# Graph layer on one core: a fifth tile of a chunk is fetched row by row by SyncE and ScalarE

### What does this kernel compute?

```python
edge_index = jnp.stack([src, dst])
...
msg = jax.nn.relu(x[src] + edge_attr @ We + be)
aggr = jax.ops.segment_sum(msg, dst, num_segments=x.shape[0])
h = (1.0 + eps_gin) * x + aggr
h = jax.nn.relu(h @ W1 + b1) @ W2 + b2
h = jnp.where(h >= 0, h, NEG_SLOPE * h)
mu = jnp.mean(h, axis=-1, keepdims=True)
var = jnp.mean((h - mu) ** 2, axis=-1, keepdims=True)
return (h - mu) / jnp.sqrt(var + LN_EPS) * gamma + beta
...
x = _layernorm(x + _L0_gnn_ref(x, edge_index, edge_attr_32, ...), axis=-1)
```

### Which lines change?

Tile 6 of group 2 of a chunk's fourth turn (turn 3) is no longer gathered by GpSimd but fetched row by row in the chunks that have that turn and are not the first. Its source numbers are listed into job_nodes at group 4 of the chunk. SyncE issues rows 0 to 79 in groups 15 to 20, and ScalarE rows 80 to 127 in groups 15 to 18. The other four tiles are issued in other groups than before: SyncE's tile 4 in groups 4 to 14 (before 4 to 18), its tile 1 in 21 to 29 and 0 to 3 (before 19 to 29 and 0 to 3), ScalarE's tile 0 in 19 to 29 (before 16 to 29); ScalarE's tile 2 stays. job_rows has no memory of its own any more and lies on key_table, which is used only in the setup; ScalarE waits once for the stores that read key_table.

```diff
--- before.py
+++ after.py
@@ -80,12 +80,12 @@
 TABLES = [(FAR_FROM + j * P, 1, min(P, NFAR - j * P), TG - 1, j * P) for j in range(-(-NFAR // P))]
 TABLES += [(FAR_FROM + LATE, TURN, NLATE, TG - 2, NFAR)]
 NFAR_ALL = NFAR + NLATE
-DIRECT_Q = {0: 3, 1: 2, 2: 4, 4: 1}
+DIRECT_Q = {0: 3, 1: 2, 2: 4, 3: 2, 4: 1}
 DIRECT_TILE = TG - 2
 JOBS = sorted(DIRECT_Q)
-LISTED_AT = {4: 0, 2: 0, 1: 12, 0: 15}
-SP_JOBS = {4: list(range(4, 19)), 1: [*range(19, 30), *range(4)]}
-ACT_JOBS = {2: [1, 2, 3, 5, 6, 7, 8, 10, 11, 12, 13, 14], 0: list(range(16, 30))}
+LISTED_AT = {4: 0, 2: 0, 3: 4, 1: 12, 0: 15}
+SP_JOBS = {4: (0, P, range(4, 15)), 3: (0, 80, range(15, 21)), 1: (0, P, [*range(21, 30), *range(4)])}
+ACT_JOBS = {2: (0, P, [1, 2, 3, 5, 6, 7, 8, 10, 11, 12, 13, 14]), 3: (80, P, range(15, 19)), 0: (0, P, range(19, 30))}
 AT_ONCE = 4
 INDEX_AHEAD = 2
 assert P * CB == CLASS and CLASS & (CLASS - 1) == 0 and LAST <= CB and NLATE <= P and NFAR_ALL <= 512
@@ -171,7 +171,8 @@
 
         far_keys = nc.dram_tensor("far_keys", (NFAR_ALL, P), I32, kind="Internal").ap()
         job_nodes = sb("job_nodes", [len(JOBS), P], I32)
-        job_rows = sb("job_rows", [P, len(JOBS), D])
+        job_rows = key_table[:].rearrange("p j k -> p (j k)")[:, 0:len(JOBS) * D].bitcast(F32)
+        job_rows = job_rows.rearrange("p (j f) -> p j f", f=D)
         x_be = nc.dram_tensor("x_be", (N, D), F32, kind="Internal").ap()
 
         const = sb("const", [P, 3 + GWIN + NG + NCLASSES])
@@ -433,11 +434,12 @@
                 act.dma_start(job_nodes[JOBS.index(j):JOBS.index(j) + 1, :],
                               src[bass.ds(g, 1), :, DIRECT_TILE]).then_inc(nodes_loaded[j], 16)
 
-        def load_rows(eng, engine, j, nth, group, groups):
-
-            batches, at_job = P // AT_ONCE, JOBS.index(j)
-            first, end = (k * batches // groups * AT_ONCE for k in (group, group + 1))
-            if first == 0:
+        def load_rows(eng, engine, j, nth, at_group, rows_of):
+
+            low, high, groups = rows_of
+            batches, at_job, group = (high - low) // AT_ONCE, JOBS.index(j), list(groups).index(at_group)
+            first, end = (low + k * batches // len(groups) * AT_ONCE for k in (group, group + 1))
+            if group == 0:
                 eng.wait_ge(nodes_loaded[j], 16 * nth)
                 eng.sem_inc(job_begun, 1)
             _, nodes = nc.values_load_multi_w_load_instructions(
@@ -448,10 +450,10 @@
 
         def sp_jobs(sp, chunk, at_group):
 
-            for j, groups in SP_JOBS.items():
+            for j, rows_of in SP_JOBS.items():
                 nth = nth_tile(j, at_group, chunk)
-                if at_group in groups and not no_tile(j, nth):
-                    load_rows(sp, mybir.EngineType.SP, j, nth, groups.index(at_group), len(groups))
+                if at_group in rows_of[2] and not no_tile(j, nth):
+                    load_rows(sp, mybir.EngineType.SP, j, nth, at_group, rows_of)
 
         def act_jobs(act, chunk, at_group):
 
@@ -459,10 +461,10 @@
                 nth = nth_tile(j, listed, chunk)
                 if at_group == listed and not no_tile(j, nth):
                     act_list(act, j, nth)
-            for j, groups in ACT_JOBS.items():
+            for j, rows_of in ACT_JOBS.items():
                 nth = nth_tile(j, at_group, chunk)
-                if at_group in groups and not no_tile(j, nth):
-                    load_rows(act, mybir.EngineType.Activation, j, nth, groups.index(at_group), len(groups))
+                if at_group in rows_of[2] and not no_tile(j, nth):
+                    load_rows(act, mybir.EngineType.Activation, j, nth, at_group, rows_of)
 
         def dve_onehot(dve, turn, q):
             g, s = TURN * turn.n + q, q % SLOTS
@@ -985,6 +987,7 @@
                             if k + 2 < NCLASSES:
                                 act_load_class(act, k + 2)
                     turns(1, FAR_TURN)
+                    act.wait_ge(keys_stored, 16 * len(TABLES))
                     for k in range(NCLASSES - XB_BUFFERS, NCLASSES):
                         act.wait_ge(x_be_stored[k % XB_BUFFERS], stored_by(k))
                     for i in range(FAR_TURN, TURNS_PER_CHUNK):
```

### What did one profiled run look like?

How to read it: one execution, slowest core, us unless ns; L and a number is a source line. 1 busy time by engine, 2 the same in 40 slices (tenths; PEclk the granted TensorE clock), 3 DMA queues, 4 the chain that set the end, 5 groups by cost and what they waited for, 6 DMA issues and landing times.

```text
span 3438.7 us, 83415 instructions
## 1 busy us (share of the span) xinstructions
PE 3243.9 (94%) x21337; PEld 2590.0 (75%) x21337; DVE 2180.7 (63%) x2864; ACT 354.1 (10%) x576; POOL 2581.9 (75%) x2722
## 2 busy tenths in 40 slices
PE   2699999999999999999999999999999999999996
PEld 1477777877777877877877877778778778777775
DVE  6566666666666666666666666666667657657665
ACT  2001001001001001001001001011011011011001
POOL 7777777777777777777777777777777777777775
PEclk9999999999999999999999999999999999999998
DMA  7222222222222222222222222222222222222221
GB/s 184 68 55 53 54 57 54 56 56 56 56 53 56 58 53 58 56 53 56 58 54 54 60 57 51 59 58 54 55 56 56 54 58 55 56 55 57 53 55 41
DMA packets 305307, 201.99 MB, mean 59 GB/s; under 512 B 144906, under 2 KB 258769, under 8 KB 304504
## 3 DMA queue, kind: packets, MB, share of 16 engines
q0 software_dynamic: 86976, 89.24, 12.0%
q1 hardware_dynamic: 197446, 92.64, 10.8%
q10 hardware_dynamic: 20338, 14.02, 1.6%
HBM read 188.99 MB, written 6.64 MB: 57 GB/s over the span
## 4 chain that ended last, share of the span: by engine, by line
PE 38%; POOL 28%; issue 18%; DVE 6%; DMA 5%; SPq 2%; ACTq 2%; DVEq 1%; ACT 1%; POOLq 0%
PE far_x L747 30%; POOL rows L272 28%; PE pre L369 3%; DMA rows<-x_be,index 3%; PE win L400 3%; DVE msg L388 2%; ACTq L447 1%; DMA far_key<-far_keys 1%; DVE wide_hot L758 1%; SPq L447 1%; DVE onehot L470 1%; DVE far_hot L734 1%; DVEq L479 1%; PE ps_node L500 1%; PE far_x L749 1%
## 5 line engine op out<-in xcount | busy, mean ns | idle before, releaser
L272 POOL DMA_INDIRECT rows<-x_be,index x2622 | 2482.1, 947 | 799.6 <-issue 767.0
L747 PE MATMUL far_x<-x_parts,far_hot 128*128 128x512 f32 x10920 | 2633.3, 397 | 0.0
L747 PEld LDWEIGHTS far_x<-x_parts,far_hot 128*128 128x128 f32 x10920 | 2021.7, 188 | 456.9 <-issue 8.2
L734 DVE TENSOR_TENSOR far_hot<-far_key,dve_const 128x1664 fp32r<-128x1664 int32 x455 | 855.1, 1879 | 5.4 <-DMA far_key<-far_keys 5.0
L758 DVE TENSOR_TENSOR wide_hot<-far_x,far_mask 128x512 f32<-128x512 f32 x455 | 314.2, 690 | 846.6 <-PE far_x L749 828.1
L407 ACT ACTIVATE msg<-msg 128x512 f32<-128x512 f32 x403 | 254.5, 632 | 2455.3 <-DVE msg L388 2447.2
L388 DVE TENSOR_TENSOR msg<-pre,rows 128x512 f32<-128x512 f32 x403 | 275.9, 685 | 259.3 <-DMA rows<-x_be,index 199.6
L369 PE MATMUL pre<-We_diag,edge 64*128 64x128 f32 x3224 | 295.5, 303 | 54.8 <-DVE msg L388 54.7
L369 PEld LDWEIGHTS pre<-We_diag,edge 64*128 64x128 f32 x3224 | 217.0, 191 | 158.5 <-issue 88.5
L764 DVE TENSOR_REDUCE rows<-wide_hot 128x64 f32<-128x512 f32 x455 | 312.3, 686 | 27.8 <-DVE wide_hot L758 2.9
L400 PE MATMUL win<-onehot,msg 128*64 128x64 f32 x6448 | 283.5, 232 | 46.9 <-ACT msg L407 40.8
(11 more groups left out here) (75 smaller groups left out, 355.3 us busy)
## 6 DMA issues: line engine op xcount, KB each, us to landing
edge<-edge_groups SPq DMA_DIRECT2D x403, 128.0 KB
job_rows<-x_be SPq DMA_DIRECT2D x3200, 0.2 KB
job_rows<-x_be ACTq DMA_DIRECT2D x3200, 0.2 KB
rows<-x_be,index POOLq DMA_INDIRECT x2622
far_key<-far_keys SPq DMA_DIRECT2D x455, 64.0 KB
x_class<-x_classes ACTq DMA_DIRECT2D x13, 256.0 KB, 4.6
hT<-x_T ACTq DMA_DIRECT2D x2, 1568.0 KB, 15.0
xc<-x_chunks ACTq DMA_DIRECT2D x14, 224.0 KB
```

The source lines that it names most:

```text
L272: pool.indirect_dma_start(out=rows[:, s, t * D:(t + 1) * D], out_offset=None, in_=of, in_offset=bass.IndirectOffsetOnAxis(ap=index_of[:, t ...
L734: nc.vector.tensor_tensor(far_hot[:, buffer, :, :], far_key[:].unsqueeze(1).to_broadcast((P, NCLASSES, P)), class_nodes.unsqueeze(2).to_br ...
L747: nc.tensor.matmul(far_x[:, bank, :], far_hot[:, buffer, k, :], x_parts[:, part, k * CX:(k + 1) * CX], start=(k == 0 and part == 0), stop= ...
```

### What were the times without the change?

| | us |
|---|---|
| median of 3 runs | 3439.7 (3438.88 to 3439.81) |
| the profiled execution | 3440.56 |
| its span in the profile | 3438.7 |
| TensorE matmul busy | 3243.9 (94%) |
| GpSimd busy | 2581.9 (75%) |
| VectorE busy | 2180.7 (63%) |
| ScalarE busy | 354.1 (10%) |

### What was predicted before the run?

The prediction took GpSimd issuing gathers one after another as the bound: 3439.7 - 15.0 = 3424.7 us, plus 1 us allowed for late keys, giving 3425.7 us, range 3423 to 3434.

### Faster or slower?

The edit hardly moved the run time (+0.28%).

| | us |
|---|---|
| before, median | 3438.77 (3437.22 to 3441.45) |
| after, median | 3446.93 (3442.26 to 3460.64) |
| ratio | 1.0028, 95% interval 1.0022 to 1.0035 |
| forecast | 3425.7, range 3423 to 3434 |

The change makes the kernel 8.2 us slower, where 13 us less was forecast. The times after are also spread over 18 us, against 4 us before. The profiled execution of the kernel after took 3442.26 us, the fastest of them all, so its trace shows the loss at its smallest.

What follows compares the result with a forecast made beforehand.

Steps and rivals of the forecast that it cites:

- GpSimd sets the time, and a gather less is worth 1.248 us: In steady chunks GpSimd's gathers, 1.248 us each, set the pace; one fewer in chunks 1 to 12 saves 15.0 us.
- the predicted sum of 3424.7 us: Whole kernel: 3439.7 us before, less 15.0 us for twelve gathers, before 1 us allowed for late keys.
- TensorE takes nothing back: In a steady chunk, 200 gathers need 249.7 us, still above TensorE's 245.2 us busy, so TensorE reclaims none of the gain.
- ScalarE's share costs nothing: ScalarE's queue gets 48 more rows a chunk and ScalarE one more copy; the sum charges no time for them.
- SyncE's queue has room on average, and the lag is a microsecond or two, which the key's lead covers: SyncE's waits, about 70 us a chunk, take 44 us more; fifth-tile groups need 8.6 us against 8.4; lead covers it.
- The price of a row, 0.55 us: On SyncE's queue, 3.50 us per 8-row batch plus about 1 us before the first: some 0.55 us a row.
- The other side: SyncE falls behind the far keys' lead, VectorE and TensorE stall ending each fourth turn: 3445 us; slower given 0.07.
- The memory of the rows: The memory taken over for the fetched rows adds one wait of ScalarE, long met.

### Why was the prediction wrong?

The prediction said: GpSimd's gathers set the time; one gather less in each of twelve chunks brings 12 x 1.248 = 15.0 us; TensorE has room for it; and the added row loads fit into the idle time of the queues of SyncE and ScalarE. It came out at 3425.7 us, and 3446.93 us was measured, against 3438.77 before. In what follows a turn is six groups of eight tiles, and a chunk five turns, numbered from 0.

**The main cause.** SyncE's queue became the bottleneck above all in the third turn of a chunk (turn 2). It issues, in order, the edge loads, the 80 added rows together with those of two other tiles, and the keys of TensorE's selected tiles. With the change a turn of this queue holds up to 76 rows and lasts 52.5 us, where GpSimd's 40 gathers take 40 x 1.248 = 49.9 us. The keys came late, VectorE waited 297 us for them in place of 5 us, 16.3 of every 26.0 us in turn 2, and everything behind that instruction on VectorE was late. The rows buffers then came free late, so that GpSimd waited 52.0 us for them in place of 33.5 us. With SyncE's 80 rows left out and all else of the change kept, the kernel took 3424.86 us: the rows cost 3446.9 - 3424.9 = 22 us and ate the 14 us that the rest of the change gains. With 16 of the 80 rows handed to ScalarE and the whole computation done it took 3424.29 us, and the turn with most rows on the queue, 72, lasts 49.8 us there.

**GpSimd sets the time, and a gather less is worth 1.248 us: nearly right, where the queue keeps up.** The two kernels just named gain 13.6 and 14.2 us against the kernel before timed beside them (3438.5 us), of the 15.0 forecast. That they lie within 0.5 us of the predicted sum of 3424.7 us is in part luck, as that sum started from 3439.7 us. In them VectorE waits over 200 us for gathered rows, as it did before the change (199.6 us).

**TensorE takes nothing back: right, to about 1 us.** At 3424 us the kernel still runs at the pace of the gathers: GpSimd has 33% of the chain that ended last and never waits longer than 0.3 us for a free buffer. Where the missing 0.8 to 1.4 us of the gain went is not shown.

**ScalarE's share costs nothing: right.** Leaving its 48 rows out gave 3448.13 us, no change. With 64 rows in its queue in place of 48, and 64 in SyncE's, the kernel was fast (3424.29 us).

**SyncE's queue has room on average, and the lag is a microsecond or two, which the key's lead covers: wrong.** This is the step that failed. The six groups that load the fifth tile were priced at 8.6 us each, about 52 us together; they take 54.4 us on the queue, where the gathers of six groups take about 50 (before the change the queue took 48.6 us for them). The lag is over 4 us in place of 1.6, and it was not covered; no figure had been given for the key's lead. Three things were in this step.

1. The price of a row, 0.55 us, was not too low. A group with 12 rows takes 7.2 us in the trace after, where the prediction's price gives 12 x 0.55 + 1.3 = 7.9 us. Four rows more in a group lengthen it by 1.8 us, 0.46 us a row.
2. The missing term is the second key of a turn's sixth group. It can be asked for only when the first has landed and been used: 2.8 us of transfer and 1.9 us of VectorE, 4.9 us between the two issues in which the queue does nothing. Summed over a turn of six groups with 76 rows, the prediction's own price gives 76 x 0.55 + 6 x 1.3 = 49.6 us, which looks level with 49.9; with the 4.9 us it is 54.5 us, clearly over (52.5 us measured, as a row costs less than its price). A smaller term, the index load once a turn, was missing too: its group takes 8.4 to 8.9 us with 12 rows, 1.2 to 1.7 us more than the others. The mean idle time of 70 us a chunk hid this. A steady chunk had 66 us before the change, and half of it (33.6 us) stood between the two keys of the sixth groups, where this program has no row load to issue.
3. The added rows came right behind those of the tile for turn 4, whose loads the change had drawn together from 15 groups to 11, 72 rows in the turn before. So the queue entered the critical turn with no slack to use up: turn 1 lasts 49.8 us on it (the sum of its six groups in the trace after), as long as the gathers. The prediction looked only at the six groups of the added tile.

How narrow the edge is was shown by the split of the rows: 64 for SyncE gives 3424.3 us, 76 gives 3432.6, 80 gives 3446.9. With 80 rows begun one group earlier it was 3438.3 us, the turn with too much being the one before. The price is thus set by the load of a turn and by its placing. A group of 16 rows adds no more to the queue than its rows (9.1 us, against 7.2 with 12 and 5.4 with 8). Whether crowding within a turn costs the kernel something beyond that stays open.

**The other side was named but given 7 in 100.** The prediction's strongest way to a slower kernel was this very mechanism, at 3445 us, with the stall at the end of the fourth turn; most of it came a turn earlier (VectorE waits 16.3 us for keys in the third turn of a chunk and 5.3 in the fourth). Its chance was too low: the margin had been put together from a mean over a chunk and from six groups summed without the second key and without the turn ahead of them.

**The gain and the loss don't add up.** With the twelve gathers kept beside the row loads the kernel took 3452.4 us and not 3446.9 + 15. The twelve gathers are worth some 3 to 6 us here in place of 15, as the late queue holds GpSimd up as well. The memory of the rows, which now lie on a table of the setup, has no part in it: the two kernels at 3424 us have the same. Nor do the added rows themselves come late: none of ScalarE's copies waits for them in the trace after.

DMA: Bandwidth & Descriptors of the Trainium skill (section Anatomy of one DMA — SWDGE (gpsimd) path) gives a fixed cost of about 2 us a DMA, most of it the wait for confirmed writes; by its fit for GpSimd's path a key of 64 KB would take about 2.15 us, an estimate. The trace shows 2.8 and 3.0 us for two keys on SyncE's queue, which is another path, and this is the figure that counts. The direction agrees: most of a key's time is not the issue (0.36 us), and a buffer that is fetched and used in turn pays all of it. How much of it is the confirmed write no run here shows.

### What carries over to other kernels?

Idle time of an in-order DMA queue, averaged over a loop, is no room for more work: sum the queue over the stretch between two points where it must be on time, round trips through a single buffer included, and compare that with the bottleneck's time for the same stretch. Moving work off a bottleneck pays in full only until the receiver's stretch is as long as the bottleneck's; here 16 of the 336 rows that the queue issues in a chunk decided between 14 us gained and 8 us lost. When the gain doesn't come, look for the wait that has grown (5 to 297 us), and at what that instruction holds up behind it.

### What did the runs show of the hardware?

The issues kept a steady pace: a gather of 128 rows every 1.25 us on GpSimd, row after row, and a row load every 0.41 us on SyncE's queue, of which 0.23 us is the DMA's own record. The register loads ahead of a group's rows took 0.72, 0.95 and 1.17 us for 8, 12 and 16 rows, in the chain of waits of the kernel after; the last two, in the stretch shown above, stand ahead of 16 and of 12 rows:

```profile
1930.87 1.17 SPq L445
...
1945.00 0.95 SPq L445
```

The times spread more where SyncE's queue is near its limit: 3442 to 3461 us over 20 executions after and 3426 to 3446 us over 9 with 76 rows for SyncE, against 3437 to 3441 us before. Why a full queue should spread them is not shown.
